# Layer 1's last normalisation on ScalarE and GpSimd, and its wide products and gelus by pairs of blocks

**Trace summary.** The page is one execution under the profiler, slowest core; times in us unless marked ns, Lnnn a source line. Parts: engine busy times, 40 slices in busy tenths (PEclk is TensorE's granted clock), DMA queues, the critical chain, the costliest instruction groups (busy, mean ns, idle before and its releaser), DMA issues. The chain is left out here.

```text
span 1355.8 us, 24452 instructions
## 1 busy us (share of the span) xinstructions
PE 883.9 (65%) x5107; PEld 774.2 (57%) x5107; DVE 1029.9 (76%) x2702; ACT 746.6 (55%) x2535; POOL 903.4 (67%) x1008
## 2 busy tenths in 40 slices
PE   3626665665565565567996686776686687676784
PEld 1325565555554554556874575666575576666673
DVE  3728787787687687795674888988988888889576
ACT  3304755755755655664550455755755755746675
POOL 4567777777777777731437777777777777773254
PEclk9756766776877877878998878878887887888798
DMA  7598777777777777740138788788888888885001
GB/s 195 164 212 240 243 246 227 231 245 229 230 244 226 232 244 218 243 164 13 48 100 240 216 277 268 238 279 270 246 267 271 253 256 274 261 250 163 1 1 48
DMA packets 227465, 280.48 MB, mean 207 GB/s; under 512 B 48901, under 2 KB 176547, under 8 KB 223734
## 3 DMA queue, kind: packets, MB, share of 16 engines
q1 hardware_dynamic: 185552, 167.97, 40.0%
q0 software_dynamic: 39936, 109.11, 27.2%
q10 hardware_dynamic: 1830, 1.86, 0.5%
HBM read 239.72 MB, written 39.08 MB: 206 GB/s over the span
## 5 line engine op out<-in xcount | busy, mean ns | idle before, releaser
L544 POOL DMA_INDIRECT KV<-kv_table,idx x832 | 803.3, 966 | 271.9 <-issue 258.0
L840 PE MATMUL PS<-QW,OHT 128*128 128x128 f32 x1664 | 305.9, 343 | 167.9 <-DVE PR L1132 139.6
L840 PEld LDWEIGHTS PS<-QW,OHT 128*128 128x128 f32 x1664 | 274.2, 248 | 188.8 <-issue 183.5
L670 ACT ACTIVATE AGG<-AGG,PC,RCS x800 | 309.2, 386 | 2.2 <-ACT AGG L666 1.5
L885 PE MATMUL PS<-OH,KV 128*128 128x128 f32 x1600 | 237.8, 304 | 30.0 <-ACT AGG L670 27.5
L885 PEld LDWEIGHTS PS<-OH,KV 128*128 128x128 f32 x1600 | 221.5, 218 | 44.6 <-issue 41.6
L1132 DVE TENSOR_TENSOR PR<-KV,PS 128x512 f32<-128x512 f32 x208 | 140.5, 676 | 132.1 <-DMA KV<-kv_table,idx 130.3
L666 ACT ACTIVATE AGG<-PS 128x127 f32 x800 | 208.6, 261 | 0.8 <-issue 0.7
L1125 DVE TENSOR_TENSOR KV<-KV,PS 128x1024 f32<-128x1024 f32 x104 | 125.5, 1207 | 73.4 <-DMA KV<-kv_table,idx 65.5
L662 ACT ACTIVATE PC<-PS 128x4 f32<-128x4 f32 x200 | 33.7, 169 | 236.8 <-PE PS L885 225.8
L860 PE MATMUL PS<-ident,AL 128*128 128x128 f32 x52 | 24.0, 461 | 197.6 <-DVE AL L1219 197.6
(11 more groups left out here) (162 smaller groups left out, 1274.5 us busy)
## 6 DMA issues: line engine op xcount, KB each, us to landing
QW<-q_table SPq DMA_DIRECT2D x832, 64.0 KB
REL<-rel_dram SPq DMA_DIRECT2D x52, 512.0 KB
window_dram<-OH SPq DMA_DIRECT2D x25, 1024.0 KB
OH<-window_dram SPq DMA_DIRECT2D x50, 512.0 KB, 6.5
KV<-kv_table,idx POOLq DMA_INDIRECT x832
EA<-in_edge_batch SPq DMA_DIRECT2D x52, 256.0 KB, 8.1
kv_table<-KV SPq DMA_DIRECT2D x50, 128.0 KB, 1.7
q_table<-KV SPq DMA_DIRECT2D x50, 64.0 KB, 1.6
```

The costliest lines, as they stand in the source:

```text
L544: g.indirect_dma_start(KV[:, s, j, :], None, kv_table, bass.IndirectOffsetOnAxis(ap=idx[:, s, j:j + 1], axis=0)).then_inc(gathered[s][hh], 16)
L670: sc.activation(AGG[:, ds(at, 1)], AGG[:, ds(at, 1)], ACT.Identity, bias=PC[:, m:m + 1], scale=RCS[:, n % SLOTS, j:j + 1]).then_inc(S["act ...
L840: last = te.matmul(o, OHT[:, q // 2, e0:e0 + P], QW[:, n % 2, 4 * q + m, :], start=True, stop=True)
```

**Starting point.**

- time, median of 3 runs: 1359.81 us (1354.95 to 1359.92)
- the profiled execution's own time / its span: 1357.61 us / 1355.8 us
- busy over the span: PE, DVE, ACT, POOL: 883.9, 1029.9, 746.6, 903.4 us
- first and last addition of the narrow product in layer 1 (DVE, L1415): 1280.36 and 1339.47 us
- busy in 1280 to 1340 us: PE, DVE, ACT, POOL: 51.1, 45.1, 47.2, 33.3 us
- granted TensorE clock, 1265 to 1280 / 1280 to 1290 / 1290 to 1300 us: 0.70 / 0.93 / 1.00
- a ScalarE activation of 128x1024 (L647, another stage): mean 1134 ns

**Computes.**

```python
def layer1(x, edge_index, edge_attr, ...):           # D = 128, FFN 512, 3125 nodes, 53125 edges
    ...                                              # attention over the edges: agg
    conv = agg.reshape(n, D) + x @ Wskip + bskip
    h = _ln(conv + x, g1, b1)
    ffn = jax.nn.gelu(h @ Wf1 + bf1, approximate=False) @ Wf2 + bf2
    return _ln(ffn + h, g2, b2)

x = _layernorm(x + layer0(x, edge_index, ...), axis=-1)
x = _layernorm(x + layer1(x, edge_index, edge_attr_64, ...), axis=-1)
```

**Change tried.** In layer 1 only. The second LayerNorm was `(Y - mean) * gain` on VectorE and then `that * root + X` on VectorE. Now VectorE makes a shift of a quad (`-mean * root`), ScalarE normalises the block (`normalise_sum`), GpSimd multiplies it by the gain (`scale_last`), and VectorE adds it to the input with a plain addition. The wide product takes two blocks at once: its moving operand has 256 columns, and its result lies in two banks, two pieces to a bank; pairs alternate between banks 2, 3 and 4, 5. The gelus take 128x256 at once. The buffers of the transposed blocks and of the gelus are doubled. The order of the steps changes with it: transposes, `affine`, `normal2` and the residuals run two or three steps further ahead of the narrow product, and `add_input` and what follows it two steps further behind.

```diff
--- before.py
+++ after.py
@@ -145,6 +145,8 @@
         xn2 = [tail[:, 8 + k, 0:D] for k in range(2)]
         hT2 = [tail[:, 8 + k, D:2 * D] for k in range(2)]
         q_out = [tail[:, 10 + k, 0:D] for k in range(4)]
+        gT_pair = [tail[:, 4 * k:4 * k + 4, :] for k in range(2)]
+        hT2_pair = [tail[:, 8 + 2 * k:10 + 2 * k, D:2 * D] for k in range(2)]
         last_windows = KV[:, (G - SLOTS) % SLOTS, 0:J // 2, :].rearrange("p j d -> p (j d)")
         kv_flat = KV[:, :, :, :].rearrange("p s j d -> p (s j d)")
         pr_flat = PR[:, :, :].rearrange("p a n -> p (a n)")
@@ -193,7 +195,7 @@
             gain_done weight_done sum_done total_done sums_turned zrow_done sums_kept sums_back zin_done z_done inv_done
             alpha_done rc_done rcd_done at_ready rce_ready rcs_ready oh_ready pv_ready agg_ready
             pc_ready act_col count_turned ga_ready last_oh_ready last_copy last_col fb_made x_pair skip_ready skip_added
-            xn2_ready tp2_ready ht2_ready aggr_step var_a var_b var_c root_a root_b root_c shift_a shift_c
+            xn2_ready tp2_ready ht2_ready aggr_step var_a var_b var_c root_a root_b root_c shift_a shift_b shift_c z_made z_scaled
             """.split()
         S.update((n, sem(n)) for n in counts)
 
@@ -557,6 +559,11 @@
                     pool.wait_ge(*done("xn_ready", NB + n + 1))
                     g.tensor_tensor(X[:, at], xn[n % 2], GB[:, 3, :], ALU.add).then_inc(S["x_kept"], 1)
 
+                def scale_last(n):
+                    at = slice(n * P, (n + 1) * P)
+                    pool.wait_ge(*done("z_made", n + 1))
+                    g.tensor_tensor(Y[:, at], Y[:, at], GB[:, 2, :], ALU.mult).then_inc(S["z_scaled"], 1)
+
                 def affine(n):
                     at = slice(n * P, (n + 1) * P)
                     pool.wait_ge(*done("tp2_ready", NB + n + 1))
@@ -580,15 +587,17 @@
                     g.tensor_tensor(FB[:, 1, :], FB[:, 1, :], GB[:, 1, :], ALU.add).then_inc(S["fb_made"], 1)
                 else:
                     pool.wait_ge(*done("fb_made", 1))
-                    for s in range(-4, NB + 9):
+                    for s in range(-4, NB + 11):
                         if quad_ended(s - 1):
                             inverse_root(1, *quads[(s - 1) // 4])
-                        if quad_ended(s - 6):
-                            inverse_root(2, *quads[(s - 6) // 4])
-                        if in_nodes(s + 1):
-                            affine(s + 1)
-                        if quad_at(s + 8) and s >= 0:
-                            inverse_root(0, *quad_at(s + 8))
+                        if quad_ended(s - 8):
+                            inverse_root(2, *quads[(s - 8) // 4])
+                        if in_nodes(s - 7):
+                            scale_last(s - 7)
+                        if in_nodes(s + 3):
+                            affine(s + 3)
+                        if quad_at(s + 10) and s >= -2:
+                            inverse_root(0, *quad_at(s + 10))
 
 
         @block.scalar
@@ -746,6 +755,22 @@
                         sc.activation(gT[k][:, c, :], PS[2 + k][:, c * P:(c + 1) * P], ACT.Gelu,
                                       bias=bf1[l][:, c:c + 1]).then_inc(S["gelu_ready"], 1)
 
+                def turned_pair(n):
+                    p = n // 2
+                    act.wait_ge(*done("tp2_ready", NB + n + 1))
+                    act.wait_ge(*done("hidden_ready", NB + p - 1))
+                    sc.activation(hT2_pair[p % 2][:, n % 2, :], turned2_of, ACT.Identity, bias=gb[:, 7:8],
+                                  scale=gb[:, 6:7]).then_inc(S["ht2_ready"], 1)
+
+                def gelus_pair(p):
+                    w = min(2, NB - 2 * p) * P
+                    act.wait_ge(*done("hidden_ready", NB + p + 1))
+                    act.wait_ge(*done("ffn_ready", NB + 2 * p - 2))
+                    for c in range(4):
+                        bank = PS[2 + 2 * (p % 2) + c // 2]
+                        sc.activation(gT_pair[p % 2][:, c, 0:w], bank[:, c % 2 * 2 * P:c % 2 * 2 * P + w], ACT.Gelu,
+                                      bias=bf1[1][:, c:c + 1]).then_inc(S["gelu_ready"], 1)
+
                 def next_turned(n):
                     act.wait_ge(*done("tp_ready", NB + n + 1))
                     sc.activation(AGG[:, n * P:(n + 1) * P], turned_of, ACT.Copy).then_inc(S["ht_ready"], 1)
@@ -756,6 +781,13 @@
                         b, w = quads[n // 4]
                         act.wait_ge(*done("shift_a", b + w))
                     sc.activation(Y[:, at], Y[:, at], ACT.Identity, bias=SHIFT[0][:, one], scale=ROOT[0][:, one]).then_inc(S["xn2_ready"], 1)
+
+                def normalise_sum(n):
+                    at, one = slice(n * P, (n + 1) * P), slice(n, n + 1)
+                    if n % 4 == 0:
+                        b, w = quads[n // 4]
+                        act.wait_ge(*done("shift_b", b + w))
+                    sc.activation(Y[:, at], Y[:, at], ACT.Identity, bias=SHIFT[1][:, one], scale=ROOT[1][:, one]).then_inc(S["z_made"], 1)
 
                 def normalise_last(n):
                     at, one = slice(n * P, (n + 1) * P), slice(n, n + 1)
@@ -775,15 +807,17 @@
                         if in_nodes(s - 6):
                             next_turned(s - 6)
                 else:
-                    for s in range(-5, NB + 11):
-                        if in_nodes(s + 1):
-                            turned2(s + 1)
-                        if in_nodes(s):
-                            gelus(s)
-                        if in_nodes(s + 5):
-                            normal2(s + 5)
-                        if in_nodes(s - 11):
-                            normalise_last(s - 11)
+                    for s in range(-7, NB + 13):
+                        if in_nodes(s + 4):
+                            turned_pair(s + 4)
+                        if s % 2 == 0 and in_nodes(s + 2):
+                            gelus_pair(s // 2 + 1)
+                        if in_nodes(s + 7):
+                            normal2(s + 7)
+                        if in_nodes(s - 6):
+                            normalise_sum(s - 6)
+                        if in_nodes(s - 13):
+                            normalise_last(s - 13)
 
 
         @block.tensor
@@ -974,6 +1008,26 @@
                         last = te.matmul(ffn_of, gT[k][:, c, :], W2[l][:, c, :], start=(c == 0), stop=(c == 3))
                     last.then_inc(S["ffn_ready"], 1)
 
+                def widen_pair(p):
+                    w = min(2, NB - 2 * p)
+                    pe.wait_ge(*done("ht2_ready", NB + 2 * p + w))
+                    pe.wait_ge(*done("gelu_ready", 4 * (NB + p - 1)))
+                    if p == 1:
+                        pe.wait_ge(*done("last_copy", 2 * J))
+                    for c in range(4):
+                        bank = PS[2 + 2 * (p % 2) + c // 2]
+                        o = bank[:, c % 2 * 2 * P:c % 2 * 2 * P + w * P].rearrange("p (b n) -> p b n", b=w)
+                        last = te.matmul(o, W1[1][:, c * P:(c + 1) * P], hT2_pair[p % 2][:, 0:w, :], start=True, stop=True)
+                    last.then_inc(S["hidden_ready"], 1)
+
+                def narrow_of_pair(n):
+                    p, k = n // 2, n % 2
+                    pe.wait_ge(*done("gelu_ready", 4 * (NB + p + 1)))
+                    pe.wait_ge(*done("ffn_added", NB + n))
+                    for c in range(4):
+                        last = te.matmul(ffn_of, gT_pair[p % 2][:, c, k * P:(k + 1) * P], W2[1][:, c, :], start=(c == 0), stop=(c == 3))
+                    last.then_inc(S["ffn_ready"], 1)
+
                 def next_turn(n):
                     pe.wait_ge(*done("xn_ready", NB + n + 1))
                     pe.wait_ge(*done("ht_ready", NB + n))
@@ -999,6 +1053,17 @@
                                          start=False, stop=(m == w - 1))
                     last.then_inc(S["skip_ready"], w)
 
+                if l:
+                    for s in range(-4, NB):
+                        if quad_at(s + 11) and s >= -3:
+                            attention(*quad_at(s + 11))
+                        if s % 2 == 0 and in_nodes(s + 2):
+                            widen_pair(s // 2 + 1)
+                        if in_nodes(s + 4):
+                            turn2(s + 4)
+                        if in_nodes(s):
+                            narrow_of_pair(s)
+                    continue
                 for s in range(-2, NB + 7):
                     if quad_at(s + 9) and s >= -1:
                         attention(*quad_at(s + 9))
@@ -1089,7 +1154,7 @@
                 dve.wait_ge(*done("seen_step", 3))
                 v.tensor_tensor(loopC, loopC, countC, ALU.is_gt).then_inc(S["loops_step"], 1)
 
-            stats, aggregates, aggregated = Tally("stat_step"), Tally("aggr_step"), {}
+            stats, aggregates = Tally("stat_step"), Tally("aggr_step")
             for l in range(2):
                 def first_stats(b, w):
```

(37 more changed lines are left out.)

**Effect.** Run time went up by 0.62%.

The changed kernel is slower: 1367.24 us median (1364.26 to 1369.53, 11 runs) against 1359.81 us, ratio 1.0062 (95% interval 1.0045 to 1.0079). Its profiled execution took 1365.60 us, span 1363.9 us.

The account below looks back on a forecast made before the run. It took TensorE as nearest to full, no engine full, held back by VectorE's order; 5 us of gaps closed less 1.7 us for head and drain gives 3.3 us less: 1356.5 us, range 1350.5 to 1361.0.

Parts of the forecast that it names:

- The durations of the work: Layer 1's last 90 us: 50 wide gelus 19.6 us, 25 normalisations 12.5, 25 GpSimd products 11.6; wide products save TensorE almost nothing.
- VectorE's relief: Layer 1's feed-forward part: VectorE loses 9.2 us of scaling and a little second pass, regains about 1; some 10 us go.
- VectorE's queue as the limit inside: Between narrow-product additions: the addition freeing the one bank stands behind a whole quad's residual, 4.27 us for one block.
- At most 8 us of TensorE's gaps can close; I take 5.: 1280 to 1340 us: TensorE's gaps close by 5 us, as ScalarE is now as full and GpSimd's roots lie between products.
- The head, put at +1.0 us: Start of layer 1's feed-forward blocks: the first pair waits for two blocks and two wide products at low clock, +1.0 us.
- The drain, put at +0.7 us: End of layer 1: a shift, a normalisation and a GpSimd product more in the chain, part hidden, +0.7 us.
- The way to slower: VectorE's additions wait for ScalarE and GpSimd, nothing won inside, head and drain cost 4 us: 1364 us; slower 0.05.

**Why the prediction was wrong.**

The forecast was 1356.5 us, 3.3 us faster, with a range up to 1361.0 and a chance of 0.05 for slower by over 0.5%; the change made it 7.4 us slower, 1367.24 against 1359.81 us, ratio 1.0062 (1.0045 to 1.0079).

Three stretches are told apart below. The head runs from VectorE's residual of the third quad in layer 1 to its first addition of a narrow product, the inside from there to the last such addition, the drain from there to the end of the span. The kernel before has 6.9, 59.1 and 16.3 us, the changed one 12.2, 59.0 and 20.1. All these are read from one profiled execution of each kernel.

**The main cause.** In the changed loops ScalarE does the gelus of a pair ahead of the second transposed copy of the next pair, so TensorE's next wide product can't start before the gelus are over. Wide product, transpose and first copy of the next pair, gelus, normalising passes and second copy form a ring of 5.2 us for two blocks. With the gelus alone moved one step later in ScalarE's order, the kernel took 1358.59 us against 1357.28 for the kernel before on the same chip (ratio 1.0018, 1.0003 to 1.0032): 24 intervals took 53.9 us instead of 59.0, and the head fell from 12.2 to 9.3 us (6.9 before the change). That is 7.9 of the 8.9 us by which the profiled end of layer 1 had grown, in one edit that leaves the arithmetic alone. The rest is mostly GpSimd's order in the drain, with its product by the gain behind a root that waits for VectorE. With both orders mended the kernel took 1355.63 us, level with the 1356.72 of the kernel before on the same chip (ratio 0.9992, 0.9976 to 1.0007). The three stretches together, 79.0 us in one profiled execution, were 3.4 us shorter than the old 82.4; the medians show 1.1 us of that.

Point by point:

- *The durations of the work.* The forecast had 50 wide gelus at 19.6 us, 25 normalisations at 12.5 and 25 GpSimd products at 11.6. They took 19.8 (18.7 for 48 wide ones and 1.1 for the four of the last block), 12.5 and 11.2 us. This held. The wide products were forecast to save TensorE almost nothing; at full clock a pair's took 1.99 us, 1.89 with the ring open, where two of single blocks took 2.12. VectorE's relief was overrated. The forecast put it at some 10 us from 9.2 us of scaling, a little of the second pass, and 1 us of shifts given back. The second pass gave 0.3 us, so these terms come to 8.5 us. Inside, without the blocks whose last passes lie behind it, VectorE's busy time fell from 44.7 to 38.5 us, 6.2 and not 10. One reason is that the plain addition took 384 ns on average, hardly less than the 398 ns of the fused pass that it replaced.
- *VectorE's queue as the limit inside.* The forecast had TensorE held by VectorE's residual of a whole quad, which stands ahead of an addition, and counted on the relief of VectorE. The runs show little of it. With the new normalisation alone, which gives that relief, the three distances between additions over a whole quad's residual went only from 12.0 to 11.7 us in sum, and the inside from 59.1 to 57.8. With the pairs alone, where VectorE keeps both passes, the three came to 10.5 us, with the whole change to 10.0, and there the other 21 intervals took back what they gave (47.1 to 49.0 us).
- *"At most 8 us of TensorE's gaps can close; I take 5."* This is the step that failed inside: 0.1 us was won and not 5. It added up busy times of engines and never followed one pair through the new order of the loops. A new wait took what was to be won, TensorE idle for 7.7 us until the transposed copies (0.7 before), 5.4 of them inside. With the ring opened the inside took 53.9 us, 5.2 under the kernel before. That this is close to the 5 of the forecast is luck in part, as the forecast had it from the relief of VectorE, and the open ring lets the next pair's wide product run beside the gelus; how the 5.2 us divide between the two was not measured.
- *The head, put at +1.0 us.* It was +5.2. The forecast counted a pair instead of a block. It missed that the first narrow product stands, as before, behind the second wide one, which the ring now holds until the first pair's gelus are done, and that the two wide products take 3.8 and 3.3 us at a granted clock of 0.50 and 0.58. With only the pairs and VectorE's old normalisation the head was 12.1 us, with only the new normalisation 6.9, so it is all of the pairs.
- *The drain, put at +0.7 us.* It was +3.8. The forecast counted the added links of a chain as partly hidden. In the trace VectorE waits 1.6 us twice for a product that GpSimd could have made earlier but had queued behind a root. With the product put first the drain was 17.6 us instead of 20.1. The other 1.3 us over the old 16.3 may be the added links, which the forecast had at 0.7; that was not tried apart.
- *The way to slower.* The forecast's counter-case, 1364 us with nothing won inside and 4 us lost in head and drain, named the outcome. It was too small by 5 us (9.0 were lost there), and slower by over 0.5% had a chance of 0.05 only. Its mechanism was another, VectorE's additions waiting for ScalarE and GpSimd. VectorE did wait 4.7 us for GpSimd's new product; with that product put ahead of the root nearly all of this wait was gone, and the inside took 58.6 us, 0.4 less.

Three edges stay open. The first is time ahead of the stage that the change touches: in the profiled executions of the seven kernels the third residual starts between 1272.5 and 1276.9 us, though the rounds over the edges and the layer ahead of it are not altered. With the new normalisation alone the time was 6.5 us over the kernel before, of which the three stretches explain 2.5 only. The second is the drain: with only the product put first the time did not fall (ratio 1.0067 against 1.0062 for the change), so that part is seen in one trace and not in the medians. The third is the last 1.8 us of the head, 8.8 against 6.9 us with both orders mended; the pair's first product took 3.4 us there, for the most part at the low clock, where a single block's took 2.1, which would explain 1.3 of them, but this was not tried apart.

**What to carry to other kernels.**

When work is batched in a software pipeline, write out the first engine-to-engine ring for one batch: if the batch's second half is prepared by an engine behind its work on the batch before, the two stages that used to overlap now alternate, whatever the busy times say. An idle time that moves to a new releaser (here 7.7 us ahead of the wide product until the transposed copy) tells of it at once. In an in-order queue an instruction that waits for a late partner goes behind those whose inputs are ready.

**What the runs showed of the hardware.**

- The clock of a product went with what TensorE did before it, not with the level shown while it stood nearly idle. After 2.9 us with only 0.48 us of TensorE work, the next wide product had a granted clock of 0.58 in the mean and took 3.33 us; after 1.7 us with 0.54 us of work it had 1.00 and took 1.99. Within the 2.9 us the clock was shown as 1.00. The Trainium skill, "TensorE: Matmul & The Clock Gate", section "What's actually happening", has the clock set by how busy TensorE has been recently, with the throttled state as the default. The trace agrees with that: half speed, 1.2 GHz, in the first wide product of 3.78 us, full speed right behind it, and half again during the product behind the 2.9 us of little work.
- VectorE's plain addition of two SBUF blocks took 0.28 us while GpSimd was not in its way. It took 0.53 us when it began 0.07 us inside one of GpSimd's products. Where it began 0.02 us behind the start of a GpSimd addition it took 0.28 us and GpSimd's took 0.61, where they mostly take 0.45. All three from the changed kernel's timeline:

```profile
1301.89 0.61 POOL L572 TENSOR_TENSOR Y<-Y,FB 128x128 f32<-128x128 f32 x1
1301.91 0.28 DVE L1510 TENSOR_TENSOR X<-Y,X 128x128 f32<-128x128 f32 x1
...
1304.90 0.28 DVE L1510 TENSOR_TENSOR X<-Y,X 128x128 f32<-128x128 f32 x1
...
1313.88 0.46 POOL L570 TENSOR_TENSOR Y<-Y,GB 128x128 f32<-128x128 f32 x1
1313.95 0.53 DVE L1510 TENSOR_TENSOR X<-Y,X 128x128 f32<-128x128 f32 x1 [0.37 <-POOL Y L565]
```

  The Trainium skill, "SBUF — State Buffer", section "SBUF: two separate sides", says that VectorE with two SBUF inputs and GpSimd reading SBUF take one pair of ports in turn, each for its whole instruction. The trace agrees as far as it goes: in the last pair the addition ends at 1314.48 us, 0.14 us after GpSimd's product, and lasts 0.25 us longer than alone, and in the first pair it is GpSimd's addition that is longer. The GpSimd work that it meets in these pairs is not the product that was moved there: both kernels have it, and VectorE's fused pass before met it too, 0.54 against 0.34 us. With such meetings the mean of the plain addition is 384 ns and that of the fused pass was 398.
- Doubling a ScalarE gelu from 128 to 256 columns took it from 376 to 477 ns. Gelus in a row overlap: 100 single ones kept ScalarE busy for 28.5 us and 48 wide ones for 18.7, so that two single ones cost 0.57 us and a wide one 0.39.
